# Second attention: projection and sum of squares one head sooner, statistics of the incoming rows three heads later

## The diff under test

On TensorE the projection of block b + 2 stands after head 1 in place of head 2, and so do its squares on ScalarE. On VectorE the sum of the squares stands after head 2 and the four small operations on it remain after head 3. The statistics of the incoming rows of block b + 3 move from heads 1 and 2 to heads 4 and 5, and their layer norm from head 9 to head 10. The statistics and moments of the outgoing rows move from heads 10 and 11 to heads 11 and 12. No operation is added or removed, and GpSimd's list is as it was.

```diff
-        STATS_AT, NORM_AT = 1, 9
+        STATS_AT, NORM_AT = 4, 10
...
-                        if with_parts and h == 2:
+                        if with_parts and h == 1:
                             project(b + 2)
...
-                        if with_parts and h == 2:
+                        if with_parts and h == 1:
                             squares(b + 2)
...
                         if with_x and h == NORM_AT:
                             layernorm_in(b + 3)
 
-                        if with_parts and h == 3:
+                        if with_parts and h == 2:
                             v.wait_ge(sq_ok, b + 3)
                             norm(v.tensor_reduce(ss[:], sq[:].rearrange("p w (h e) -> p (w h) e", e=HEAD1), AX.X, ALU.add))
+                        if with_parts and h == 3:
                             norm(v.tensor_scalar(ss[:], ss[:], 1.0 / HEAD1, RMS_EPS, ALU.mult, ALU.add))
...
-                        if with_out and h == 10:
+                        if with_out and h == 11:
                             statistics(b - 1)
-                        if with_out and h == 11:
+                        if with_out and h == 12:
                             moments(b - 1)
```

## The computation

```python
x = _layernorm(x + _L0_ffn_ref(x, ...), axis=-1)
# _L1_attn_ref
qkv = (x @ qkv_w.T).reshape(B, N, 3, H, Dh)
q, k, v = (qkv[:, :, 0], qkv[:, :, 1], qkv[:, :, 2])
q = _rmsnorm(q, q_norm_w)      # q * rsqrt(mean(q * q over 8) + eps) * w
k = _rmsnorm(k, k_norm_w)
attn = jnp.einsum('bnhd,bmhd->bhnm', q * scale, k)
attn = jax.nn.softmax(attn, axis=-1)
out = jnp.einsum('bhnm,bmhd->bnhd', attn, v).reshape(B, N, C)
x = _layernorm(x + out @ proj_w.T + proj_b, axis=-1)
```

## Where the time went without the edit

| what | before |
|---|---|
| median of 3 runs (lowest to highest) | 2540.77 us (2540.68 to 2541.34) |
| the profiled execution: own time, span | 2542.81 us, 2540.8 us |
| busy: TensorE, VectorE, ScalarE, GpSimd | 2248.3 us, 1947.5 us, 1566.2 us, 1181.7 us |
| busy shares of the span | 88%, 77%, 62%, 47% |
| mean granted clock of TensorE, as a share of full speed | 0.961 |

### Profiler output for the unedited kernel

The page is one execution under the profiler, slowest core; times in us unless marked ns, Lnnn a source line. Parts: engine busy times, 40 slices in busy tenths (PEclk is TensorE's granted clock), DMA queues, the critical chain, the costliest instruction groups (busy, mean ns, idle before and its releaser), DMA issues. The chain is left out here.

```text
span 2540.8 us, 57578 instructions
## 1 busy us (share of the span) xinstructions
PE 2248.3 (88%) x16717; PEld 1540.1 (61%) x16717; DVE 1947.5 (77%) x4482; ACT 1566.2 (62%) x4232; POOL 1181.7 (47%) x2147
## 2 busy tenths in 40 slices
PE   2999999999999999998979669999999999957675
PEld 1777777777777777776646345555555555535454
DVE  6777878778777777775645468888888888669997
ACT  2666666666667666663323258788878887734443
POOL 1444444444444444446611345555655565235665
PEclk9999999999999999998989879999999999988988
DMA  7200000000000000000122100000000000000000
GB/s 222 83 1 0 0 0 0 0 0 0 0 0 0 0 0 0 0 1 30 49 72 73 45 5 8 6 6 4 6 6 6 4 6 5 1 3 15 14 14 21
DMA packets 49546, 44.87 MB, mean 18 GB/s; under 512 B 6528, under 2 KB 40512, under 8 KB 49472
## 3 DMA queue, kind: packets, MB, share of 16 engines
q1 hardware_dynamic: 42256, 29.65, 4.0%
q0 software_dynamic: 6016, 13.64, 1.8%
q10 hardware_dynamic: 1200, 0.67, 0.1%
HBM read 24.02 MB, written 19.92 MB: 17 GB/s over the span
## 5 line engine op out<-in xcount | busy, mean ns | idle before, releaser
L487 POOL TENSOR_TENSOR a_probs<-a_probs,a_rden 128x256 f32<-128x256 f32 (+1 forms) x512 | 413.0, 828 | 617.1 <-DVE a_rden L527 617.1
L449 ACT ACTIVATE a_probs<-a_masked,a_nmax 128x128 f32<-128x128 f32 (+1 forms) x1024 | 451.8, 447 | 4.3 <-DVE a_nmax L521 1.3
L1623 DVE TENSOR_REDUCE q_nmax<-ps 128x2 f32<-128x512 f32 x512 | 346.1, 688 | 66.0 <-PE ps L1232 63.8
L516 DVE TENSOR_TENSOR a_masked<-ps,a_mask 128x768 f32<-128x768 f32 x256 | 245.2, 958 | 144.3 <-PE ps L364 142.8
L435 ACT ACTIVATE a_qkT<-ps 128x512 f32<-128x512 f32 x256 | 151.9, 593 | 310.0 <-PE ps L354 310.0
L1386 ACT ACTIVATE gate_up<-ps 128x512 f32<-128x512 f32 x512 | 297.5, 606 | 52.4 <-PE ps L1257 44.4
L521 DVE TENSOR_REDUCE a_nmax<-a_masked 128x2 f32<-128x256 f32 (+1 forms) x512 | 259.2, 548 | 8.9
L364 PE MATMUL ps<-a_qkT 64*128 64x128 f32 (+1 forms) x2048 | 237.1, 350 | 3.5 <-ACT a_qkT L435 1.4
L1232 PE MATMUL ps<-pool_a 128*128 128x256 bf16 x1024 | 199.7, 278 | 44.4 <-DVE q_nmax L1623 34.9
L374 PE MATMUL ps<-ident,a_probs 128*128 128x128 f32 x1536 | 209.8, 273 | 1.0 <-POOL a_probs L487 0.9
L374 PEld LDWEIGHTS ps<-ident,a_probs 128*128 128x128 f32 x1536 | 183.6, 141 | 27.7 <-POOL a_probs L487 2.3
(11 more groups left out here) (270 smaller groups left out, 4758.6 us busy)
## 6 DMA issues: line engine op xcount, KB each, us to landing
sorted_x<-pool_a SPq DMA_DIRECT2D x5, 1024.0 KB, 9.8
e_x<-sorted_x SPq DMA_DIRECT2D x80, 64.0 KB, 1.7
sorted_y<-e_y POOLq DMA_DIRECT2D x40, 128.0 KB, 2.2
gate_up<-in_gate_up SPq DMA_DIRECT2D x1, 4096.0 KB, 13.9
out<-f_o SPq DMA_DIRECT2D x32, 128.0 KB, 1.8
sorted_x<-b_rows,slot POOLq DMA_INDIRECT x64
sorted_x<-pool_a SPq DMA_DIRECT2D x16, 64.0 KB, 1.5
q_y_rows<-sorted_y,q_at POOLq DMA_INDIRECT x64, 2.5
```

The lines of the kernel that those rows point to most:

```text
L449: e = act.activation(probs[:, c % 2, g, part], masked[:, c % 2, g, part], ACT.Exp, bias=nmax[:, c % 2, w, g:g + 1], accum_out=den[:, c % 2 ...
L487: g.tensor_tensor(part, part, spread(rden[:, c % 2, w, :], (w + 1) * P), ALU.mult).then_inc(p_ok, 1)
L516: v.tensor_tensor(masked[:, c % 2], b_s[:, :, 0:COLS], across(row, 2), ALU.add).then_inc(masked_ok, 1)
L1623: v.tensor_reduce(nmax[:, :, h], b_rows[h % 2].rearrange("p (w t) -> p w t", w=WIN), AX.X, ALU.max, negate=True).then_inc(max_ok, 1)
```

## Expected

In the second attention no engine was the only limit, so only waits counted. A loss of 0.85 us in each of 29 full steps, 24.6 us, gave 2565 us, range 2545 to 2579 us.

## On the chip

Slower: a run takes 2.0% more time than it did.

The changed kernel takes 2591.59 us (median of 4 runs, 2587.3 to 2593.38) against 2540.72 us for the kernel before on the same chip: ratio 1.0199, 95% interval 1.0186 to 1.0211, so it is slower by 50.9 us. The profiled execution has a span of 2591.7 us.

A forecast was written before the change was run, and what follows sets the result against it.

The forecast's parts named there:

- The layer norm and keep_x: Second attention: layer norm behind head 10's maximum delays keep_x, rest of q and ScalarE's second part; loss 0.7 to 1.1 us a step.
- the stacks' transposes: ScalarE in the second attention: held parts and exponentials run without a gap to these at 1750.50, so little is taken back.
- The early projection: TensorE, second attention: one head sooner it starts hardly earlier, TensorE stalls, head 2's scores follow it; no term in the sum.
- no single limit: Second attention: TensorE, VectorE and ScalarE pass work on in order, about 22.7 us a step, so only waits count.
- no sooner: Second attention: inverse roots gain no earlier start, as head 3's maximum stands between the squares' sum and the rest.
- The wait for the roots: VectorE ahead of normalizing, second attention: waits 0.58 us a step for GpSimd's inverse roots; most expected to stay.
- The opposing case: Second attention: roots come sooner, VectorE's 0.58 us goes, kernel ends near 2530 us; faster by over 0.2% given 0.10.
- The moved statistics: Second attention: moving the statistics of the outgoing rows is neutral.

## Afterwards

### Why the prediction was wrong

Forecast was 2565 us, range 2545 to 2579 us, and slower; the direction was right, the size about half: +24 us forecast against +50.9 us measured, outside the range.

**The main cause of the measured outcome is two delays of about equal size, one in each half of the step, that add up.** The projection one head sooner, with its squares and nothing else, costs 23.7 us by itself: TensorE stands still ahead of it where it had made head 2's scores. The layer norm of the incoming rows one head later costs 25.5 us by itself, and is worth 22.7 us when it is put back in the changed kernel. The forecast had only the second.

**The layer norm and keep_x: right, in mechanism and size.** The forecast was that the layer norm one head later would end 0.8 us later or more, that keep_x on GpSimd, with no slack ahead of it, would move with it, and then the rest of q and ScalarE's second part, at 0.7 to 1.1 us a step. That move alone raised the step by 0.85 us, from 23.13 to 23.98 us, the forecast's own likeliest value. That the two agree to the last digit is luck, as the range was 0.7 to 1.1 us. Its path is shown by a kernel with all of the change, in which GpSimd makes the first rest of q ahead of keep_x: it gave back 25.9 us (+25.0 us where the change has +50.9 us) with the layer norm still late; a small part of that may be the new order's own, as putting the layer norm back gave 22.7 us. The forecast had the delay reach TensorE at the stacks' transposes behind ScalarE's work. It reaches TensorE sooner: the transposed x stands behind those parts in ScalarE's order, and the transposes of the maxima at head 13 waited 1.2 us a step for it, where that wait was seen twice in the whole kernel before. The Trainium skill, Perfetto Trace Analysis, "Tensor Engine Instruction (MATMUL, LD_WEIGHTS)", says that ScalarE, VectorE and GpSimd each execute strictly first in, first out. The trace agrees: in the changed kernel ScalarE's first part of q, which GpSimd's rest of q reads, is done at 1761.01 us, and that rest starts at 1762.97 us, behind a keep_x that waited 1.12 us.

**The early projection: the step that failed.** The forecast said, rightly, that the projection "starts hardly earlier; TensorE stalls instead, and head 2's scores come out behind the projection". It then put nothing for this in the sum, and reasoned only about VectorE's 0.58 us wait for the inverse roots. With the projection and its squares alone moved, what was put at nothing is 0.67 us a step: the projection started 0.77 us behind the last copy of the stacks against 0.76 us before, and TensorE stood still ahead of it for 0.59 us a step (11.8 us in 20 times), while its matmuls' wait for the row maxima stayed as it was (21.4 us against 21.1 us in 500). The forecast took the stage to have no single limit. But by the windows of the kernel before, with the granted clock at 1.00, TensorE is busy 186.11 of 200 us there, 93%, and between the projection and head 8 its timeline marks one pause, of 0.20 us: head 8's row scores came 7.16 us behind the projection before and 7.81 us with the projection sooner, so nothing took the delay up on the way.

Head 2's and head 3's late scores also reach VectorE, whose sum of the squares stands behind their maxima. So the roots came later as well, and the normalizing began 9.49 us behind the projection in place of 8.78 us. In the changed kernel itself the sum began no later than before (2.42 us behind the projection against 2.40), but its rest stood behind head 3's maximum, and the normalizing began 9.57 us behind the projection. The forecast had the roots start "no sooner" and put no price on their start being later. Which of the two paths carries the 0.67 us is not shown, as both are late by about the same time. With the sum and its four small operations sooner too, the wait for the roots was gone and the kernel still took 30.8 us more (+0.97 us a step); but TensorE then had a new wait of 0.41 us for head 3's maximum, so that VectorE's order does matter, by 0.30 us a step there, and early roots without such a wait were not tried.

**The wait for the roots: right that it would stay.** The forecast was that most of the 0.58 us a step stays. It stayed, 0.57 us a step in the changed kernel. The opposing case, that it would go and the kernel end near 2530 us, is answered by the kernel in which it did go: it was slower by 30.8 us, and the normalizing there stood behind head 8's maximum, which itself came late from TensorE.

**The moved statistics: right, neutral.** With the layer norm put back and both sets of statistics left in their new places the kernel is at +28.2 us, and with them in their old places too at +31.6 us.

**Not foreseen: about 6 us in the stage behind.** It is part of the loss of every kernel in which the sum and its rest are split over two heads, and of no other (last section). Taken one after another from the kernel before to the changed one, the moves cost 23.7 us for TensorE and ScalarE, 31.6 - 23.7 = 7.9 us for the split on VectorE (these 6 us within it), 28.2 - 31.6 = -3.4 us for the statistics, 50.9 - 28.2 = 22.7 us for the layer norm. They add up to 50.9 us by construction, and the kernels ran on different chips, each against the kernel before on its own. The step itself was read as 22.7 us where it is 23.13 us, which changed nothing.

### What to carry to other kernels

An operation moved to an earlier place in an engine's order gains nothing if it was already waiting there: look for its wait at the old place, and if it has one, count the whole time of what it displaced as a stall on that engine, in full where the engine has hardly a gap behind it, and follow the displaced work to the engines that wait for it. An operation moved to a later place is to be followed through every in-order list that waits for it, to the first engine that has other work queued behind the wait. If several reasons point the same way, give each a term of its own in the sum: here one of two equal halves was described and then left at zero.

### What the runs showed of the hardware

The stage behind, the quantized feed forward, has the same code in all kernels. From the first to the last of its first scalings on GpSimd (line 246, 32 times) it took 262.5 us in the kernel before, 262.8 with the late layer norm alone, 262.2 and 261.9 in the two kernels with the early projection and no split of the sum, but 269.1 us in the changed kernel, 268.7, 269.2 and 269.5 in the three others with the split sum. VectorE's and GpSimd's lines there, in the changed kernel and in the kernel before:

```profile
2428.99 0.88 DVE L1901 TENSOR_TENSOR f_h<-f_h,ps 128x704 f32<-128x704 f32 x1
2430.11 0.89 DVE L203 TENSOR_REDUCE f_hs<-f_h 128x44 f32<-128x704 f32 x1 [0.24 <-DVE f_h L1901]
...
2432.27 1.65 DVE L241 SCALAR_TENSOR_TENSOR f_xgrid<-f_xstep,f_xgrid 128x256 f32<-128x256 f32 x1
...
2432.25 1.38 POOL L246 TENSOR_TENSOR f_grid<-f_h,f_hs 128x704 f32<-128x704 f32 x1
```

```profile
2382.59 0.88 DVE L1900 TENSOR_TENSOR f_h<-f_h,ps 128x704 f32<-128x704 f32 x1
...
2383.59 0.89 DVE L203 TENSOR_REDUCE f_hs<-f_h 128x44 f32<-128x704 f32 x1
...
2385.76 0.42 DVE L241 SCALAR_TENSOR_TENSOR f_xgrid<-f_xstep,f_xgrid 128x256 f32<-128x256 f32 x1
...
2385.83 1.60 POOL L246 TENSOR_TENSOR f_grid<-f_h,f_hs 128x704 f32<-128x704 f32 x1
```

In about every second pass VectorE pauses ahead of the maxima (line 203). Between 2300 and 2500 us this pause is 0.12 or 0.13 us in the kernels without the split, and 0.24 or 0.25 us (once 0.50) in those with it: in 9 of 22 passes of the changed kernel and 11 of 22 of the three others. What follows depends on which engine starts first. Where the rounding of line 241 starts 0.06 to 0.09 us ahead of GpSimd's scaling, it takes 0.42 or 0.43 us, and the scaling takes 1.58 to 1.61 us in place of 1.38; so it is in 11 of 23 passes of the kernel before. Where it starts 0.02 to 0.29 us behind the scaling, the rounding takes 1.49 to 1.65 us; so it is in all 22 passes of each kernel with the split. The Trainium skill, SBUF — State Buffer, "SBUF: two separate sides", says that a VectorE operation with two inputs in SBUF and a GpSimd operation that reads SBUF take one shared pair of ports as an exclusive lock, and the later one waits. The trace agrees in both directions: this rounding has two such inputs, and whichever of the two starts second takes longer. So 0.12 us more of pause can cost more than its length by the order that it brings about. That this makes up the 6 us is an argument from these rows; no run changes it alone.

Why the pause is longer, in code that the split does not touch, stays open. The four kernels with the split have 5 more instructions in their traces, semaphore operations of 0.02 us each on VectorE at its wait for the row scores (line 1622 of the changed kernel, from 1481.0 to 2219.3 us), all ahead of this stage.
